# Taking 38 matmuls without a reader out of the second half of a gated cross-attention and mixture-of-experts block

## The chip, the cores and the metric

The kernel runs on one core of one Trainium2 chip. The metric is the device time of one execution in microseconds (us), as the median over several runs. A core has five engines that run their own instruction streams and meet through semaphores: TensorE (PE: matmuls, transposes), VectorE (DVE), ScalarE (ACT), GpSimd (POOL) and SyncE (SP, which issues DMA transfers). TensorE's clock has two levels, 1.2 and 2.4 GHz; the profile records which one was granted.

## The reference

Two gated residual layers over x of shape (4, 512, 256), in float32:

```python
x = x + tanh(g_xattn[0]) * xattn(layernorm(x), ctx, ctx)      # 16 heads of 16, relu features of 64
x = x + tanh(g_ffn[0])   * ffn(layernorm(x))

def xattn(query, key, value):                    # linear attention
    q, k, v = query @ Wq + bq, key @ Wk + bk, value @ Wv + bv          # split into heads
    qf, kf = relu(q @ Wf + bf), relu(k @ Wf + bf)
    kv = einsum('bshf,bshd->bhfd', kf, v)
    out = einsum('bshf,bhfd->bshd', qf, kv) / (einsum(qf, sum_s kf) + EPS)
    return out @ Wo + bo

def ffn(x):
    sh = ln(silu(x @ sw1.T + sb1) * (x @ sw2.T + sb2)) * s_ln_g + s_ln_b
    shared_out = sh @ sw3.T + sb3
    x_moe = x[index_b, index_t]                                        # 512 gathered rows
    expert_scores = sigmoid(x_moe @ eg_w.T + eg_b)                     # 8 experts
    top1 = argmax(expert_scores + exp_bias)
    weights = softmax([sigmoid(x_moe @ sg_w.T + sg_b), expert_scores[top1]])
    z = ln(silu(x_moe @ ew1[e].T + eb1) * (x_moe @ ew2[e].T + eb2)) * sel_ln_g + sel_ln_b
    expert_out = (z @ ew3[e].T + eb3)[top1]
    return shared_out.at[index_b, index_t].set(weights[0] * shared_out[index] + weights[1] * expert_out)
```

## The kernel before

A batch of 512 tokens is one unit of work, and there are four (NB = 4); tokens lie in four tiles of 128 (T = 4), the 256 features in two halves (KD = 2). Each engine has its instructions written out by hand in one order, and semaphores (`wait_ge`) hold it where it needs another. There is no planner: what stands first in an engine's function runs first.

Products that need accuracy are made of three float32r products each (`mm3`, lines 366 to 370), of a high and a low part of each operand. ScalarE writes the high part, VectorE or POOL the low part by a subtraction; a product waits for both. A transpose on TensorE is a matmul with `ident_sb`.

TensorE's stream has three parts. First, thirty products of zeros and the attention passes: `attention(0)` and a loop over batches 1 to 3 (lines 552 to 557). Second, the feed-forward layer on all batches, written out from line 605: `ffn_up(b, n)` and `up_again(b)` (16 and 32 products of 256 columns, with a bias product in bf16 in front of each sum), `z_t(b)` (four transposes of the normalised hidden rows), `ffn_down(b, ...)`, between them `out_proj(NB - 1, ...)` of the last batch's attention and `rows_t(n, ...)`, the transposes of the next batch's rows. Third, from line 632, the experts on the gathered rows: transposes of `xgn`, 16 gate products of 9 columns (line 640), then `expert_up`, masks, and `expert_down`.

In the second part the helper `keep_busy(n)` (line 547) stands at five places, with 10, 8, 8, 6 and 6 products. Each is a bf16 product of 128 rows with 256 columns from `ones3` and `bias3` into one half of `bank[5]`, which nothing reads before it is written again. They carry no semaphore. In order, they stand ahead of `out_proj(NB - 1)` (which waits for `aT_ready`, the low part by VectorE), `up_again(3)` (`rows_lo_ready`, VectorE), `ffn_down(2)` (`zT_ready`, POOL's `z_low(2)`, line 1512), the transposes of `xgn` (`xgn_ready`, ScalarE), and the gate products (`xg_full`, ScalarE's copies, line 925).

Of the kernel before, what the change touches and what calls it, by code (L numbers as in the profile page):

```python
# [31 lines left out]
def flamingo_block(nc, x, ctx_t, w_q, w_k, w_v, w_o, w_f_diag, rows_a, rows_b, cols, sw12, sw3, w_gate, ew, eb, index,  # L32
# [33 lines left out]
    with ExitStack() as ctx:  # L66
        def sb(name, shape, dt=F32):
            return ctx.enter_context(nc.sbuf_tensor(name, shape, dt))
# [25 lines left out]
        ones3 = sb("ones3", [P, P], BF16)  # L94
        bias3 = sb("bias3", [P, 2 * H + D], BF16)
# [107 lines left out]
        bank = [ctx.enter_context(nc.psum_tensor(f"bank{i}", [P, 512], F32)) for i in range(8)]  # L203
# [4 lines left out]
        def halves(b):  # L208
            return b[:].rearrange("p (t d) -> p t d", t=2)
# [155 lines left out]
        def _(pe):  # L365
# [14 lines left out]
            def transposes(src, dst, k, done):  # L380
                for t in range(T):
                    last = pe.transpose(dst[:, t * P:(t + 1) * P], src[:, t, k * P:(k + 1) * P], ident_sb[:])  # L382
                last.then_inc(done, 1)
# [14 lines left out]
            def out_proj(b, dsts):  # L398

                pe.wait_ge(aT_ready, 2 * b + 2)  # L400
                for n, dst in enumerate(dsts):
                    for t in (2 * n, 2 * n + 1):
                        for k in range(KD):
                            last = mm3(halves(dst)[:, t % 2, :], cut(aT2, ALL, k, tok(t)), cut(wo2, ALL, k),
                                       k == 0, k == KD - 1)
                    last.then_inc(pe_wo, 1)
# [137 lines left out]
                    last = pe.transpose(quarters(bank[0])[:, n, :], kvs[:, n, :], ident_sb[:])  # L544
                last.then_inc(pe_kvt, 1)

            def keep_busy(n):

                for _ in range(n):
                    pe.matmul(halves(bank[5])[:, 0, :], ones3[:], bias3[:, 0:256], start=True, stop=True)  # L550

            pe.wait_ge(kvd_zero, 1)
            zero_products(30)
# [19 lines left out]
            def up_again(b):  # L573
                if b < 2:
                    pe.wait_ge(xnT_ready, 2 * NB + 2 * b + 2)
                else:
                    pe.wait_ge(rows_lo_ready, KD * (b - 1))
                for n in range(2):
                    pe.wait_ge(hz_ready, 2 * b - 1 + n)
                    ffn_up(b, n)  # L580

            def z_t(b):
                if b:
                    pe.wait_ge(z_hi, b)
                pe.wait_ge(zn_ready, 4 * b + 4)
                for t in range(T):
                    last = pe.transpose(bank[4][:, t * P:(t + 1) * P], zn2[b % 2][:, t, :], ident_sb[:])
                last.then_inc(pe_zt, 1)

            def ffn_down(b, first_bank):  # L590
                pe.wait_ge(zT_ready, b + 1)
                if b < 2:
                    pe.wait_ge(x1_ready, 2 * NB)
                else:
                    pe.wait_ge(hz_ready, 2 * NB)
                for n in range(2):
                    if b:
                        pe.wait_ge(yo_ready, 2 * b - 1 + n)
                    for t in (2 * n, 2 * n + 1):
                        dst = halves(bank[first_bank + n])[:, t % 2, :]  # L600
                        bias(dst, R_SB + 2 * H)
                        last = mm3(dst, cut(zT2[b % 2], ALL, tok(t)), cut(sw3_2, ALL), False, True)
                    last.then_inc(pe_y, 1)
# [8 lines left out]
            spread(NB - 1)  # L612
            rows_t(NB + 1, True, (bank[0], bank[1]))
            pe.wait_ge(at_ready, T * NB)
            keep_busy(10)
            out_proj(NB - 1, (bank[2], bank[3]))
            rows_t(NB + 2, True, (bank[0], bank[1]))
            up_again(1)
# [2 lines left out]
            ffn_down(0, 2)  # L621
            rows_t(NB + 3, True, (bank[0], bank[1]), last_batch=True)
            z_t(1)
            keep_busy(8)
            up_again(3)
            ffn_down(1, 2)
            z_t(2)
            keep_busy(8)
            ffn_down(2, 6)
            keep_busy(6)  # L630

            pe.wait_ge(xgn_ready, 1)
            for k in range(KD):
                transposes(xgn, bank[k], k, pe_xgt)
            keep_busy(6)
            pe.wait_ge(xg_full, KD)
            pe.wait_ge(in_wg, 16)
            for t in range(MT):
# [1040 lines left out]
```

## Time and profile before

| | |
|---|---|
| median of 3 runs | 210.35 us (209.52 to 211.44) |
| the profiled execution, its own time | 211.27 us |
| its span | 209.4 us |
| mean granted clock of TensorE in it | 0.961 of 2.4 GHz |
| TensorE matmuls, busy | 182.5 us (87%), 2056 instructions |
| VectorE, ScalarE, POOL, busy | 129.9, 105.8, 120.4 us (62%, 51%, 57%) |

The span is the time from the first to the last instruction that the profile shows; times in the text are counted from its start. Matmuls are pipelined, so a matmul's own duration is longer than the distance to the next one in a dense run; the distance of their starts is their price. A granted clock of 1.00 is 2.4 GHz, 0.50 is 1.2 GHz.

### The profile page before, as it was taken

The numbers are of one execution on the slowest core, as the hardware profiler recorded it, in microseconds if no ns is written. First come the engines' busy times: TensorE is split into PE (matmuls) and PEld (weight loads), VectorE is DVE, ScalarE is ACT, GpSimd is POOL, SyncE is SP. The second block draws the span as 40 slices with busy tenths as digits, with TensorE's granted clock in tenths as the row PEclk, the third lists the DMA queues.
The fourth block names the chain that finished last, engine by engine and source line by source line (L and its number), as shares of the span: only waits on it lengthen the run. The fifth ranks groups of instructions, "written<-read, shape, count | busy, mean of one in ns | idle before, by whom it ended". The sixth has DMA issues, their size and how long they took to land.

```text
span 209.4 us, 5243 instructions
## 1 busy us (share of the span) xinstructions
PE 182.5 (87%) x2056; PEld 140.1 (67%) x2056; DVE 129.9 (62%) x350; ACT 105.8 (51%) x211; POOL 120.4 (57%) x156
## 2 busy tenths in 40 slices
PE   7879899989999999999978999678999999349580
PEld 5767657777677867788656988667766678237460
DVE  5768685796637574375844886783645778823500
ACT  4538693356924577264945478464465453050100
POOL 1023888978998399900673968734010245718961
PEclk9999999999999999999999999999799999958967
DMA  5999400270057000803000021503200200300010
GB/s 157 312 362 370 161 27 3 61 294 3 2 178 273 0 0 0 250 0 101 4 0 3 0 100 41 162 0 133 68 3 0 78 24 0 99 2 0 28 52 25
DMA packets 12113, 17.68 MB, mean 84 GB/s; under 512 B 1192, under 2 KB 9512, under 8 KB 12096
## 3 DMA queue, kind: packets, MB, share of 16 engines
q1 hardware_dynamic: 11200, 15.77, 22.8%
q0 software_dynamic: 608, 1.58, 2.4%
q8 instruction: 10, 0.16, 0.3%
q10 hardware_dynamic: 288, 0.12, 0.2%
q14 instruction: 7, 0.06, 0.1%
HBM read 11.17 MB, written 4.72 MB: 76 GB/s over the span
## 4 chain that ended last, share of the span: by engine, by line
PE 61%; DVE 16%; ACT 6%; issue 5%; DMA 5%; POOL 5%; SPq 1%; DVEq 0%; POOLq 0%; ACTq 0%
PE bank L368 14%; PE bank L369 12%; PE bank L370 12%; PE bank L445 4%; PE bank L450 3%; PE bank L425 3%; DMA xs<-in_x 3%; PE bank L434 2%; DVE st L1022 2%; DVE xnT_lo L1016 2%; PE bank L417 2%; PE bank L382 2%; DVE ctx_lo L1016 2%; POOL qf L1600 1%; DMA qf<-out,gidx 1%
## 5 line engine op out<-in xcount | busy, mean ns | idle before, releaser
L784 ACT ACTIVATE kf<-bank 128x512 f32<-128x512 f32 x24 | 12.6, 601 | 9.2 <-PE bank L417 9.2
L790 ACT ACTIVATE qf<-bank,cols_sb 128x512 f32<-128x512 f32 x24 | 14.7, 686 | 5.0 <-PE bank L425 5.0
L1438 POOL TENSOR_TENSOR ews_lo<-ew_st,ews_hi 128x512 fp32r<-128x512 f32 x12 | 15.1, 1286 | 1.3 <-ACT ews_hi L801 0.8
L1334 DVE SCALAR_TENSOR_TENSOR at<-bank,oh,at 128x256 f32<-128x256 f32 x28 | 13.6, 484 | 3.0 <-PE bank L370 1.4
L1424 POOL TENSOR_SCALAR xn<-xs,nm_cur,rs_cur 128x256 f32<-128x256 f32 x8 | 5.3, 678 | 15.4 <-PE bank L382 15.4
L368 PE MATMUL bank<-ews_hi,kT_hi 128*128 128x512 f32 x32 | 14.2, 442 | 0.0
L1512 POOL TENSOR_TENSOR ctx_lo<-kTf,ctx_hi 128x512 fp32r<-128x512 f32 x4 | 5.2, 1293 | 14.8 <-ACT ctx_hi L895 14.6
L370 PE MATMUL bank<-ews_lo,kT_hi 128*128 128x512 f32 x32 | 13.1, 411 | 0.0
L369 PE MATMUL bank<-ews_hi,kT_lo 128*128 128x512 f32 x32 | 13.1, 410 | 0.0
L773 ACT ACTIVATE ctx_hi<-at 128x512 fp32r<-128x512 f32 x8 | 4.6, 624 | 15.0 <-DVE at L1148 15.0
L562 PE MATMUL bank<-bias,ones 128*128 128x256 bf16 x32 | 9.0, 282 | 3.6 <-POOL ctx_lo L1512 2.0
L368 PE MATMUL bank<-wo_hi,ctx_hi 128*128 128x256 f32 x32 | 9.4, 294 | 1.6 <-DVE ctx_lo L1016 1.6
L382 PE MATMUL bank<-ident_sb,xn 128*128 128x128 f32 x64 | 9.3, 280 | 1.1 <-DVE xn L1090 1.1
L1022 DVE BATCH_NORM_STATS2 st<-xs 128x6 f32<-128x256 f32 x28 | 9.8, 414 | 0.3
L368 PE MATMUL bank<-ews_hi,ctx_hi 128*128 128x512 f32 x16 | 7.9, 494 | 2.3 <-issue 2.3
L1455 POOL TENSOR_TENSOR xs<-xs,tbo 128x1024 f32<-128x1024 f32 x4 | 9.5, 2388 | 0.6 <-DVE tbo L1095 0.6
L382 PEld LDWEIGHTS bank<-ident_sb,xn 128*128 128x128 f32 x64 | 6.9, 141 | 4.2 <-issue 2.3
L1148 DVE TENSOR_TENSOR at<-full,bank 128x256 f32<-128x256 f32 x16 | 5.7, 417 | 6.4 <-PE bank L461 6.4
L1424 POOL TENSOR_SCALAR xn<-x_cur,nm_cur,rs_cur 128x256 f32<-128x256 f32 x16 | 9.1, 581 | 1.0 <-POOL nm_cur L1413 1.0
L425 PE MATMUL bank<-qTf,wf_sb 32*128 32x512 f32 x64 | 9.1, 638 | 0.6 <-DVE kf L1161 0.5
L778 ACT ACTIVATE full<-bank 128x512 f32<-128x512 f32 x8 | 4.8, 598 | 9.4 <-PE bank L450 9.4
L368 PE MATMUL bank<-wv_hi,ctx_hi 128*128 128x256 f32 x32 | 9.3, 291 | 0.0
(244 smaller groups left out, 611.6 us busy)
## 6 DMA issues: line engine op xcount, KB each, us to landing
ew_st<-in_ew SPq DMA_DIRECT2D x4, 768.0 KB, 4.7
scratch_x<-xs SPq DMA_DIRECT2D x4, 512.0 KB, 4.3
out<-kf SPq DMA_DIRECT2D x4, 512.0 KB, 3.0
ctx_sb<-in_ctx_t SPq DMA_DIRECT2D x3, 512.0 KB, 6.3
xs<-in_x SPq DMA_DIRECT2D x1, 1536.0 KB, 12.3
x_cur<-xs SPq DMA_DIRECT2D x3, 512.0 KB, 6.6
ctx_sb<-in_ctx_t SPq DMA_DIRECT2D x2, 256.0 KB, 4.6
xs<-in_x SPq DMA_DIRECT2D x1, 512.0 KB, 6.7
```

Of the source, the lines that this page charges most:

```text
L368: pe.matmul(dst, lhs[0], rhs[0], start=start, stop=False)
L369: pe.matmul(dst, lhs[1], rhs[0], start=False, stop=False)
L370: return pe.matmul(dst, lhs[0], rhs[1], start=False, stop=stop)
L382: last = pe.transpose(dst[:, t * P:(t + 1) * P], src[:, t, k * P:(k + 1) * P], ident_sb[:])
L425: pe.matmul(bank[2 + g][:], wf_sb[strip(g), :], qTf[strip(g), c, :], start=True, stop=True)\
L784: act.activation(kf_flat[:, j * 512:j * 512 + 512], bank[2 + g][:], ACT.Relu).then_inc(kf_act, 1)
L790: act.activation(qf[:, j, :], bank[2 + g][:], ACT.Relu, bias=col(C_BF)).then_inc(qf_act, 1)
L1022: last = dve.bn_stats(st[:, t, :], src(t))
L1334: last = dve.scalar_tensor_tensor(acc, halves(bank[j])[:, r, :], oh[:, t, u:u + 1], addend, ALU.mult, ALU.add)
L1424: pool.tensor_scalar(xn[:, t, :], src[:, t, :], nm_cur[:, t:t + 1], rs_cur[:, t:t + 1], ALU.add, ALU.mult).then_inc(xn_ready, 1)
L1438: pool.tensor_tensor(ew2[1][:, b * ECB + n, :], ew_st[:, n, :], ew2[0][:, b * ECB + n, :].bitcast(F32), ALU.subtract).then_inc(ew_lo, 1)
L1455: pool.tensor_tensor(xs[:, rows, :], xs[:, rows, :], bc(tbo[:], T), ALU.add).then_inc(xb_ready, 1)
```

## The change

The helper `keep_busy` and its five calls go. The products of zeros at the beginning (`zero_products`) stay, and so do all waits and the order of everything else.

```diff
-            def keep_busy(n):
-
-                for _ in range(n):
-                    pe.matmul(halves(bank[5])[:, 0, :], ones3[:], bias3[:, 0:256], start=True, stop=True)
...
             pe.wait_ge(at_ready, T * NB)
-            keep_busy(10)
             out_proj(NB - 1, (bank[2], bank[3]))
             rows_t(NB + 2, True, (bank[0], bank[1]))
             up_again(1)
...
             rows_t(NB + 3, True, (bank[0], bank[1]), last_batch=True)
             z_t(1)
-            keep_busy(8)
             up_again(3)
             ffn_down(1, 2)
             z_t(2)
-            keep_busy(8)
             ffn_down(2, 6)
-            keep_busy(6)
 
             pe.wait_ge(xgn_ready, 1)
             for k in range(KD):
                 transposes(xgn, bank[k], k, pe_xgt)
-            keep_busy(6)
             pe.wait_ge(xg_full, KD)
             pe.wait_ge(in_wg, 16)
```

## Rows read from the trace of the kernel before

**Rows 1.** The page, part 2: granted clock in 40 equal slices, in tenths.

```profile
PEclk9999999999999999999999999999799999958967
```

**Rows 2.** The chain that ended last: start us, us, engine, output, line.

```profile
114.13 1.30 DVE ctx_lo L1016 x2
...
132.26 1.21 DVE kT_lo L1016 x2
...
140.93 1.29 POOL ctx_lo L1512
...
144.34 0.67 PE bank L550 x6
...
145.98 0.60 ACT full L925
```

**Rows 3.** Time line of TensorE about the first ten: start us, us, instruction, idle before.

```profile
111.86 1.09 PE L382 MATMUL bank<-ident_sb,xn 128*128 128x128 f32 x8
113.49 1.27 PE L550 MATMUL bank<-bias,ones 128*128 128x256 bf16 x10 [0.54 <-DVE at L1148]
115.48 0.39 PE L368 MATMUL bank<-wo_hi,ctx_hi 128*128 128x256 f32 x1 [0.72 <-DVE ctx_lo L1016]
```

**Rows 4.** Time line of TensorE about the first eight.

```profile
130.43 0.63 PE L587 MATMUL bank<-ident_sb,x_cur 128*128 128x128 f32 x4 [0.36 <-ACT x_cur L872]
130.90 1.04 PE L550 MATMUL bank<-bias,ones 128*128 128x256 bf16 x8
133.51 0.28 PE L562 MATMUL bank<-bias,ones 128*128 128x256 bf16 x1 [1.58 <-DVE kT_lo L1016]
```

**Rows 5.** Time line of TensorE about the second eight.

```profile
138.77 0.60 PE L587 MATMUL bank<-ident_sb,kf 128*128 128x128 f32 x4
139.20 1.04 PE L550 MATMUL bank<-bias,ones 128*128 128x256 bf16 x8
142.26 0.28 PE L562 MATMUL bank<-bias,ones 128*128 128x256 bf16 x1 [2.02 <-POOL ctx_lo L1512]
```

**Rows 6.** Time line of TensorE about both sixes.

```profile
144.18 0.83 PE L550 MATMUL bank<-bias,ones 128*128 128x256 bf16 x6
144.85 1.04 PE L382 MATMUL bank<-ident_sb,xs 128*128 128x128 f32 x8
145.72 0.82 PE L550 MATMUL bank<-bias,ones 128*128 128x256 bf16 x6
```

**Rows 7.** Time line of TensorE about the last pause.

```profile
196.63 0.40 PE L370 MATMUL bank<-ews_lo,ctx_hi 128*128 128x512 f32 x1
198.99 0.47 PE L368 MATMUL bank<-ews_hi,ctx_hi 128*128 128x512 f32 x1 [1.95 <-issue]
199.30 0.39 PE L369 MATMUL bank<-ews_hi,ctx_lo 128*128 128x512 f32 x1
199.53 0.39 PE L370 MATMUL bank<-ews_lo,ctx_hi 128*128 128x512 f32 x1
...
200.48 0.63 PE L370 MATMUL bank<-ews_lo,ctx_hi 128*128 128x512 f32 x1
200.91 0.63 PE L368 MATMUL bank<-ews_hi,ctx_hi 128*128 128x512 f32 x1
```

**Rows 8.** Stretches: length, busy us (count) of PE, PEld, DVE, ACT, POOL, granted clock, DMA.

```profile
148.00:150.00 2.00, 2.00 (x10) 1.68 (x10) 1.33 (x6) 1.19 (x4) 0.00 (x0) 0.67 0.00 0
150.00:152.00 2.00, 2.00 (x9) 1.05 (x8) 1.22 (x8) 0.13 (x1) 0.00 (x0) 0.50 0.00 0
152.00:154.00 2.00, 2.00 (x9) 1.23 (x10) 0.40 (x2) 0.72 (x4) 0.00 (x0) 0.97 0.03 8
...
198.00:200.00 2.00, 1.01 (x4) 0.86 (x5) 0.33 (x1) 0.00 (x0) 1.58 (x2) 0.97 0.00 0
200.00:202.00 2.00, 2.00 (x6) 1.56 (x5) 0.00 (x0) 0.00 (x0) 1.75 (x2) 0.50 0.01 4
202.00:204.00 2.00, 1.56 (x4) 0.75 (x3) 0.40 (x1) 0.00 (x0) 0.97 (x1) 0.67 0.31 111
```

## Prediction, made before the changed kernel ran

> **What bounds the kernel now.** I read the clock line of the page first, then the chain of waits around the five places where products without a reader stand, then the time line of TensorE (PE) at each place, and last the two stretches near the end in which the granted clock is low.
>
> The clock line shows full clock almost everywhere until slice 27 (each slice is 209.4 / 40 = 5.2 us), a 7 in the slice after it, and low digits in the last tenth of the span [rows 1]. So PE holds its upper level, 2.4 GHz, through the whole passes of attention and through the feed-forward stage in which the 38 products stand, and loses it later. Those later falls show what a fall costs. The stretches from 148 to 154 and from 198 to 204 both go from 1.00 to 0.50 and back. The shares 0.67, 0.50 and 0.97 of one mean (0.33 + 0.50 + 0.03) x 2 / 0.5 = 3.4 us at the lower level, 1.2 GHz, and 0.97, 0.50 and 0.67 of the other mean the same 3.4 us [rows 8]. Products of 512 columns start 0.23 us apart at the upper level (199.30, 199.53) and 0.43 us apart at the lower (200.48, 200.91) [rows 7]. In 3.4 us at 0.43 PE does 7.9 of them, which take 1.84 us at 0.23. One such fall, where PE sets the pace, costs 3.4 - 1.84 = **1.56 us**.
>
> The second reading is what went before the fall at 199.8. PE finished full-rate products that began at 196.63, waited 1.95 us, began again at 198.99, and was slow about 0.8 us later [rows 7]. A pause of 1.95 us between dense work at the upper level was enough there. It is not always: 1.58 us before 133.51 [rows 4] and 2.02 us before 142.26 [rows 5] went without a fall at once, both with eight products without a reader just ahead of them.
>
> **The change, part by part.** Nothing is added or moved; 38 matmuls and their weight loads go, none of which carries a semaphore. All waits remain where they are.
>
> *First ten*, 113.49 to 114.76. They stand between the wait for the normalised rows on VectorE and the wait for the low half, which VectorE delivers at 114.13 + 1.30 = 115.43 [rows 2]; out_proj follows at 115.48 after 0.72 us of idle [rows 3]. Their work hides wholly in that wait, so taking them out gives 0. PE's pause grows to 115.48 - (111.86 + 1.09) = 2.53 us.
>
> *First eight*, 130.90 to 131.94. up_again(3) starts at 133.51, when VectorE has the last low rows (132.26 + 1.21 = 133.47) [rows 2, 4]. Gain 0; the pause becomes 133.51 - (130.43 + 0.63) = 2.45 us.
>
> *Second eight*, 139.20 to 140.24. ffn_down(2) starts at 142.26, when POOL is through with the low half of the hidden rows (140.93 + 1.29 = 142.22) [rows 2, 5]. Gain 0; the pause becomes 142.26 - (138.77 + 0.60) = 2.89 us.
>
> *First six*, from 144.18. They lie between ffn_down(2) and the transposes of the gathered rows, and the chain of waits passes through them with 0.67 us [rows 2]. The transposes start at 144.85, and could start when the first of the six did: 144.85 - 144.18 = 0.67 us earlier [rows 6]. These rows were ready earlier, since no wait stands before 144.85. That is the direct gain: **-0.67 us**, passed on to the gate and the experts behind it.
>
> *Last six*, 145.72 to 146.54. They run while ScalarE copies the transposes (to 145.98 + 0.60 = 146.58) [rows 2, 6]. Gain 0; with both sixes gone PE idles here about 0.9 us.
>
> The trace has no run of these stages without the products, so the price of the three longer pauses must be bounded. Below: none of them makes the clock fall, 0 us. Above: all three do, and each stretch at the lower level lasts as long as those of rows 8, 3 x 1.56 = 4.68 us. What stands behind each pause is work that PE issues without a break and that the next engine waits for: 24 products of out_proj, then the run from 133.51 to the transposes that end at 139.37, then ffn_down(2) from 142.26 to 144.18. So nothing hides a slower PE, save partly behind the third, whose products last only 1.92 us, with the transposes after them. I take the value by the nearest row, the 1.95 us pause that lost the clock: all three new pauses are longer, by 0.50 to 0.94 us. Against that stand the 2.02 us that kept it for the moment. A fall also makes the work after it longer and denser, which should bring the clock back, and shifts what follows. I take two falls of the three: **+3.12 us**.
>
> The fall that is there already at 148.7 should stay: the gate still has 16 tiny products before the experts, now after even less work. I put no difference on it, and bounds of one fall either way (-1.56 to +1.56), the same for the one at 199.8, whose place shifts with everything before.
>
> Sum: -0.67 + 3.12 = +2.45 us. The profiled execution took 211.27 us (209.4 of span and 1.87 around it), 0.92 over the median of the three runs, 210.35; its own sum is 213.7. I carry the difference to the median: **212.8 us**.
>
> **The rivals.** *The clock holds in all three pauses.* Then only the six products on the chain count: 210.35 - 0.67 = 209.7 us, not slower than before. For it: 2.02 us of idle was passed without a fall at once, and the earlier passes show full clock without any such filler [rows 1]. Against it: the 1.95 us pause at the end. It decides on whether 2.45 to 2.89 us of nothing on PE keep the clock. By the Trainium skill, page "TensorE: Matmul & The Clock Gate", section "Why this matters for your kernels", it is longer gaps than any of these three that should be avoided between bursts; by that rule alone this rival would win. The trace does not bear that rule out, since it lost the clock after 1.95 us.
>
> *One fall only*, most likely behind the longest pause, at ffn_down(2): -0.67 + 1.56 = +0.89, 211.2 us. For it: the third pause is the longest and has only four transposes in front of it since ffn_down(1); the other two are closer to the pauses that were passed. Against it: they still exceed the one that was not.
>
> *Three falls, or one that lasts twice as long* since the work behind it is again broken by a wait: -0.67 + 4.68 = +4.01, 214.4 us. For it: each fall delays the next stage, so that work moves about the later pauses, which themselves don't shrink.
>
> *That the products don't cover anything* (all hidden, no clock kept by them) would be the first rival with its price.
>
> **How the numbers follow.** Two falls: 0.40, 212.8 us. One fall: 0.26, 211.2. Three: 0.18, 214.4. None: 0.16, 209.7. A fall more or less near the end adds 1.56 us of spread to each, so within one case a time can differ as the three runs of before do (209.52 to 211.44). The range is 210.3 to 214.6: it leaves out most of the no-fall case and the upper edge of the three-fall case, near 2 in 10. About 1% (2.1 us) is what a measurement of this kernel can tell from no change. The forecast of +2.45 lies just beyond it, so I count three quarters of the two-fall case and most of the three-fall case as slower, with a little of the one-fall case: 0.50. Faster by over 1% needs no new fall and one of the old ones gone (-0.67 - 1.56 = -2.23): 0.04. The rest is within 1%: 0.46.
>
> **What would show it.** In the profile after, the idle before out_proj, up_again(3) and ffn_down(2) should be about 2.5, 2.5 and 2.9 us; the granted clock should be near 0.50 for some 3.4 us in two of the three places, with products of 256 columns nearly twice as far apart; and the transposes of the gathered rows should follow ffn_down(2) directly. Full clock to the gate would make the forecast wrong towards 209.7; a lower clock all the way from 133 to 152 would make it wrong towards 214.4 or above.

## The result and the profile after

The changed kernel took 214.91 us at the median (213.13 to 217.15, six executions) against 210.55 us of before (209.52 to 211.77, six beside it); the ratio is 1.0175, with a 95% interval of 1.0126 to 1.0225. Run again beside before on another occasion it gave 1.0114 (1.0072 to 1.0155). The change makes the kernel slower: the mean of all its 16 executions is 214.45 us, that of the 69 executions of before beside the experiments 210.94 us, a difference of 3.5 us.

The ratios leave out executions more than 1.5% above the fastest of their kernel, but on this one core those are executions with more time at half clock (in before 18.1 us against 14.5 on the mean), which is the very thing at issue, so beside each ratio I give the mean over all executions. Each execution comes with its span and its mean granted clock, from which the time at half clock is 2 x (1 - clock) x span: 2 x 0.039 x 209.4 = 16.3 us in the profiled execution of before, 2 x 0.064 x 212.9 = 27.3 us in that of after.

The page of after, part 2, in place of [rows 1]: slices are now 5.3 us long.

```profile
PEclk9999999999999999999999999696769999959966
```

Counted from 0, slice 25 (a 6) and slices 27 to 29 are low where before there was one 7. The stretches of after, with the columns of [rows 8] (granted clock third from the end), place them:

```profile
134.00:136.00 2.00, 2.00 (x14) 1.89 (x13) 1.89 (x9) 0.69 (x3) 1.32 (x3) 0.64 0.48 165
136.00:138.00 2.00, 2.00 (x11) 1.91 (x10) 0.74 (x2) 1.22 (x4) 1.54 (x4) 0.50 0.00 0
...
144.00:146.00 2.00, 2.00 (x15) 1.86 (x14) 0.75 (x1) 0.03 (x1) 1.21 (x2) 0.70 0.53 180
146.00:148.00 2.00, 1.79 (x9) 1.39 (x7) 0.75 (x1) 0.77 (x2) 0.00 (x0) 0.50 0.09 32
148.00:150.00 2.00, 1.52 (x14) 1.52 (x14) 0.99 (x2) 2.00 (x5) 0.00 (x0) 0.94 0.69 234
150.00:152.00 2.00, 2.00 (x10) 1.39 (x10) 1.29 (x7) 1.04 (x4) 0.00 (x0) 0.91 0.00 0
152.00:154.00 2.00, 1.48 (x7) 0.95 (x7) 1.11 (x7) 0.60 (x3) 0.00 (x0) 0.50 0.00 0
154.00:156.00 2.00, 2.00 (x6) 1.21 (x4) 0.40 (x2) 0.17 (x2) 0.00 (x0) 0.50 0.00 0
156.00:158.00 2.00, 2.00 (x7) 1.34 (x7) 0.48 (x1) 0.76 (x2) 0.00 (x0) 0.50 0.00 0
158.00:160.00 2.00, 2.00 (x8) 1.21 (x7) 1.75 (x4) 1.38 (x3) 0.64 (x1) 0.88 0.00 0
```

By the same sum as for [rows 8], (0.36 + 0.50) x 4 = 3.4 us are at half clock from 134.5, (0.30 + 0.50 + 0.06) x 4 = 3.4 us from 144.6, and (0.09 + 0.50 + 0.50 + 0.50 + 0.12) x 4 = 6.8 us from 151.6. Two falls are new, and the third, which before lasted 3.4 us [rows 8], is twice as long. The time line of TensorE (PE) in after at the places of [rows 3 to 6]:

```profile
111.46 1.09 PE L382 MATMUL bank<-ident_sb,xn 128*128 128x128 f32 x8
115.18 0.36 PE L368 MATMUL bank<-wo_hi,ctx_hi 128*128 128x256 f32 x1 [2.62 <-DVE ctx_lo L1007]
115.37 0.28 PE L369 MATMUL bank<-wo_hi,ctx_lo 128*128 128x256 f32 x1
115.49 0.28 PE L370 MATMUL bank<-wo_lo,ctx_hi 128*128 128x256 f32 x1
...
133.19 0.28 PE L558 MATMUL bank<-bias,ones 128*128 128x256 bf16 x1 [2.45 <-DVE kT_lo L1007]
...
135.74 0.41 PE L370 MATMUL bank<-sw12s_lo,kT_hi 128*128 128x256 f32 x1
135.95 0.41 PE L368 MATMUL bank<-sw12s_hi,kT_hi 128*128 128x256 f32 x1
...
139.99 0.60 PE L583 MATMUL bank<-ident_sb,kf 128*128 128x128 f32 x4
143.49 0.28 PE L558 MATMUL bank<-bias,ones 128*128 128x256 bf16 x1 [2.90 <-POOL ctx_lo L1503]
...
145.67 0.41 PE L370 MATMUL bank<-sw3s_lo,ctx_hi 128*128 128x256 f32 x1
145.88 1.91 PE L382 MATMUL bank<-ident_sb,xs 128*128 128x128 f32 x8
148.48 1.95 PE L631 MATMUL bank<-wg_sb,full 128*128 128x9 f32 x16 [0.69 <-ACT full L916]
```

The three pauses are 2.62, 2.45 and 2.90 us long, and end with the same releasers as before. The clock held behind the first in this execution: products start 0.12 us apart in out_proj (115.37, 115.49). The second and third did: 0.21 us apart in up_again(3) (135.74, 135.95), and the eight transposes at 145.88 take 1.91 us where those of [rows 6] take 1.04.

### The profile page after: what moved, and what is told of

Same layout as the page of the kernel before. It is cut to its first block, busy times and chain, and to the rows that moved or that the text cites. A ratio compares the mean times of both kernels' runs of the same rounds, so it can differ in the third digit from the quotient of the medians.

```text
span 212.9 us, 5168 instructions
## 1 busy us (share of the span) xinstructions
PE 181.8 (85%) x2018; PEld 139.6 (66%) x2018; DVE 129.6 (61%) x350; ACT 106.1 (50%) x211; POOL 120.4 (57%) x156
## 3 DMA queue, kind: packets, MB, share of 16 engines
q1 hardware_dynamic: 11200, 15.77, 22.3%
## 4 chain that ended last, share of the span: by engine, by line
PE 57%; DVE 16%; ACT 9%; issue 6%; POOL 4%; DMA 4%; SPq 1%; ACTq 0%; DVEq 0%; POOLq 0%
PE bank L368 13%; PE bank L369 11%; PE bank L370 11%; PE bank L445 4%; PE bank L450 3%; DMA xs<-in_x 3%; PE bank L425 3%; DVE st L1013 2%; DVE xnT_lo L1007 2%; PE bank L382 2%; PE bank L417 2%; PE bank L434 2%; DVE ctx_lo L1007 2%; ACT qf L781 2%; POOL qf L1591 1%
## 5 line engine op out<-in xcount | busy, mean ns | idle before, releaser
L1429 POOL TENSOR_TENSOR ews_lo<-ew_st,ews_hi 128x512 fp32r<-128x512 f32 x12 | 15.1, 1283 | 1.3 <-ACT ews_hi L792 0.8
L368 PE MATMUL bank<-ews_hi,kT_hi 128*128 128x512 f32 x32 | 14.5, 452 | 0.0
L558 PE MATMUL bank<-bias,ones 128*128 128x256 bf16 x32 | 9.5, 296 | 5.4 <-POOL ctx_lo L1503 2.9
L1415 POOL TENSOR_SCALAR xn<-xs,nm_cur,rs_cur 128x256 f32<-128x256 f32 x8 | 5.3, 677 | 15.4 <-PE bank L382 15.4
```

Of the source, the lines that this page charges most:

```text
L368: pe.matmul(dst, lhs[0], rhs[0], start=start, stop=False)
L558: pe.matmul(dst, ones3[:], bias3[:, at_:at_ + 256], start=True, stop=False)
L1415: pool.tensor_scalar(xn[:, t, :], src[:, t, :], nm_cur[:, t:t + 1], rs_cur[:, t:t + 1], ALU.add, ALU.mult).then_inc(xn_ready, 1)
L1429: pool.tensor_tensor(ew2[1][:, b * ECB + n, :], ew_st[:, n, :], ew2[0][:, b * ECB + n, :].bitcast(F32), ALU.subtract).then_inc(ew_lo, 1)
```

## The experiments

All kernels are written as the number of products at the five places, in order: before is 10, 8, 8, 6, 6 and the change 0, 0, 0, 0, 0. None leaves out any part of the computation.

**One eight alone, 0, 8, 0, 0, 0** (the change, but the eight products ahead of up_again(3) stay).

> The changed kernel with the eight products ahead of up_again(3) put back, the other four places empty. Theory (the clock, place by place): the first fall of the trace after (from 134.5 us, where the products before it came 1.54 us later by its end) does not occur, the second (at ffn_down(2)) does; 1.5 us less than the changed kernel, so a ratio of about 1.010 to before. Rival (the loss comes from the long half-clock stretch over the first expert products alone, which the two missing sixes cause): that stretch stays 6.8 us long, and the ratio stays near 1.017. Rival (not the clock at all): no stretch changes its clock, and the time is that of the changed kernel.

Ratio 1.0011 (0.9956 to 1.0065); mean of ten executions 211.79 us, with 19.4 us at half clock on the mean (before beside it 15.1). Eight products get back 2.7 of the 3.5 us by the means, more than the expected 1.5 us. In its trace up_again(3) has full clock, and the falls lie elsewhere:

```profile
116.00:118.00 2.00, 2.00 (x12) 2.00 (x12) 1.60 (x8) 0.00 (x0) 2.00 (x2) 0.52 0.00 0
118.00:120.00 2.00, 2.00 (x13) 2.00 (x13) 0.66 (x1) 0.11 (x1) 1.68 (x4) 0.63 0.04 8
...
134.00:136.00 2.00, 1.66 (x14) 1.58 (x14) 0.94 (x3) 0.00 (x0) 1.92 (x3) 1.00 0.91 305
...
144.00:146.00 2.00, 2.00 (x11) 1.81 (x11) 0.75 (x1) 0.00 (x0) 0.89 (x2) 0.50 0.40 135
```

At 134 the clock is 1.00, in the unfilled ffn_down(2) at 144 it is 0.50, and now out_proj, whose ten products are missing as well, is at 0.52. The rival that puts all loss on a long stretch over the experts falls: both sixes are missing here, and that stretch is 3.4 us, from 150 to 154 at a mean clock of 0.57.

**The other eight alone, 0, 0, 8, 0, 0.**

> The changed kernel with the eight products ahead of ffn_down(2) put back, the other four places empty. Theory: the fall in up_again(3) stays (1.54 us), the one in ffn_down(2) and the transposes behind it (1.30 us) does not occur; ratio about 1.011. Rival (loss from the experts' stretch alone, by the missing sixes): ratio near 1.017 and a low stretch of 6.8 us over the first expert products. Rival (not the clock): the time of the changed kernel.

Ratio 1.0088 (1.0033 to 1.0142), between the theory's 1.011 and before; the mean over ten executions, 213.85 us (24.1 us at half clock), is nearer to the changed kernel. One execution of 220.21 us with 37.5 us at half clock weighs in it. The profiled one, 211.45 us, is among the fastest, and has full clock in up_again(3), whose pause is not filled, but a fall in out_proj: so a fall behind a given pause is a matter of the execution, and this kernel tells the places apart only by its mean.

**Both eights, 0, 8, 8, 0, 0.**

> Both eights kept, the ten and both sixes out. Theory: no fall before the gate, and the six that stood on the chain are saved (0.67 us); with the experts' low stretch as short as before (3.4 us) a ratio of 0.997, with a long one (6.8 us) 1.005. Rival (the experts' stretch is lengthened by the missing sixes alone): full clock up to the gate, but a low stretch of 6.8 us behind it, ratio 1.005. Rival (the ten cover something): a fall in out_proj, at 115 to 118 us, and 1.5 us more, ratio 1.004 to 1.012.

Ratio 1.0045 (0.9986 to 1.0105), mean 212.56 us, 22.3 us at half clock. By the trace the third rival holds: out_proj runs at half clock for the whole 6 us from 114 on. The theory's own sign is missing as well: 3.4 us are at half clock from 144.7 on, behind the pause ahead of ffn_down(2) although its eight products are there. Against the kernel with the first eight alone (211.79 us) the second eight bring nothing here, and alone they bring 0.6 us of the change's loss; what they are worth on the mean is not shown.

```profile
114.00:116.00 2.00, 1.30 (x6) 1.33 (x7) 1.82 (x6) 1.69 (x4) 1.82 (x3) 0.50 0.00 0
116.00:118.00 2.00, 2.00 (x11) 2.00 (x11) 1.00 (x7) 0.00 (x0) 2.00 (x2) 0.50 0.03 8
118.00:120.00 2.00, 2.00 (x12) 2.00 (x11) 0.49 (x1) 0.00 (x0) 1.66 (x5) 0.50 0.00 0
```

**No first six, 10, 8, 8, 0, 6**, the only one that stands on the chain of waits:

```diff
             ffn_down(2, 6)
-            keep_busy(6)
```

> The kernel before without the six products between ffn_down(2) and the transposes of the gathered rows; ten, eight, eight and the last six stay. Theory: 0.67 us less, ratio 0.997, no new fall before the gate. Rival (this six holds the clock through transposes and gate): a fall that begins before the gate, or a longer one over the experts, 0.9 to 1.8 us, ratio 1.001 to 1.006.

Ratio 0.9959 (0.9903 to 1.0014), mean 210.58 us against 210.99, 15.4 us at half clock against 15.1. The time line shows the gain at its place:

```profile
143.99 0.28 PE L370 MATMUL bank<-sw3s_lo,ctx_hi 128*128 128x256 f32 x1
144.11 1.04 PE L382 MATMUL bank<-ident_sb,xs 128*128 128x128 f32 x8
...
147.77 0.50 PE L368 MATMUL bank<-ews_hi,kT_hi 128*128 128x512 f32 x1
```

The transposes start 0.12 us after the last product of ffn_down(2), and the first expert product comes at 147.77; before, six products stood between [rows 6]. There is full clock up to the gate, as the theory has it; over the experts this execution had 6.8 us at half clock, which is the rival's sign, though not its time. The interval does not exclude 1.

**No ten, 0, 8, 8, 6, 6.**

> The kernel before without the ten products ahead of out_proj; eight, eight, six and six stay. The first four runs showed a low stretch of 3.4 to 6.8 us that begins in out_proj (114 to 117 us) wherever the ten were missing and the first eight kept. Theory now (the ten keep the clock too): such a stretch in most runs, its products on the chain, 1 to 1.6 us more than before on the mean, ratio 1.005 to 1.008, mean time at half clock 18 to 19 us instead of 15.1. Rival (the forecast's two places alone matter, the ten hide in a wait): no fall in out_proj, ratio 1.000.

Ratio 0.999 (0.994 to 1.004), which is the rival's number; mean 211.82 us against 210.91, 15.9 us at half clock against 14.6. The profiled execution has the fall:

```profile
116.21 0.55 PE L368 MATMUL bank<-wo_hi,ctx_hi 128*128 128x256 f32 x1 [2.62 <-DVE ctx_lo L1015]
116.56 0.41 PE L369 MATMUL bank<-wo_hi,ctx_lo 128*128 128x256 f32 x1
116.77 0.42 PE L370 MATMUL bank<-wo_lo,ctx_hi 128*128 128x256 f32 x1
```

The pause is 2.62 us, to the hundredth that of the changed kernel, where products then started 0.12 us apart; here it is 0.21. The clock falls there in some executions and not in others. What the ten are worth on the mean, about 0.9 us by all executions and nothing by the ratio, is not settled.

**No last six, 10, 8, 8, 6, 0.**

> The kernel before without the six products ahead of the gate; all others stay. Theory (this six keeps little, the gate's fall is there anyway): ratio 0.998 to 1.002, mean time at half clock 15 to 16 us. Rival (it shortens the experts' low stretch): that stretch 6.8 us instead of 3.4 in the trace, ratio 1.004 to 1.009, 17 to 18.5 us at half clock.

Ratio 1.0033 (0.999 to 1.0077), mean 211.16 us against 210.91, 17.1 us at half clock against 14.6. The time at half clock is the rival's, the ratio lies between; its profiled execution has full clock over gate and experts altogether. Inconclusive.

**Sixteen late products, 10, 8, 8, 0, 6**, with

```diff
             z_expert_t(3)
             expert_down(2)
+            keep_busy(16)
             expert_down(3)
```

> The kernel before without the first six, and sixteen products of the same kind put between expert_down(2) and expert_down(3), in the last pause of 1.95 us. Theory (work in a pause keeps the clock): the last fall, at 199.8 us, is gone, its 1.56 us and the six's 0.67 us are saved, ratio 0.989 to 0.994 (0.997 without the filler's part). Rival (the late pause's fall comes from POOL's late low half and would not be kept by fillers, or the fillers push expert_down(3) back): ratio 0.997 to 1.001 and a low stretch as before.

Ratio 0.9842 (0.9773 to 0.9911), median 208.15 us over four executions (207.67 to 208.61), 8.5 us at half clock: faster than before and than the changed kernel. The time line, in place of [rows 7]:

```profile
195.18 0.40 PE L370 MATMUL bank<-ews_lo,ctx_hi 128*128 128x512 f32 x1
195.42 1.92 PE L550 MATMUL bank<-bias,ones 128*128 128x256 bf16 x16
197.53 0.47 PE L368 MATMUL bank<-ews_hi,ctx_hi 128*128 128x512 f32 x1 [0.20 <-issue]
197.84 0.39 PE L369 MATMUL bank<-ews_hi,ctx_lo 128*128 128x512 f32 x1
198.07 0.40 PE L370 MATMUL bank<-ews_lo,ctx_hi 128*128 128x512 f32 x1
...
200.17 0.40 PE L370 MATMUL bank<-ews_lo,ctx_hi 128*128 128x512 f32 x1
```

The sixteen take 1.92 us of the pause and leave 0.20 us idle, and the last twelve products start 0.23 us apart to the end, where [rows 7] show 0.43 from 200.48 on. The gain, 1.6%, is more than the 1.1% at most that was expected; this execution also has no fall over the experts, so part of it may be owed to that. The mean says the same: time at half clock is 6.9 us below that of the kernel without the first six (15.4 us), which issues the same instructions up to the sixteen, and the late fall is only 3.4 us of it. The rest, over four executions, has no cause shown here.

**The same with eight ahead of the gate and five more, 10, 8, 8, 0, 8**

```diff
             expert_up(0, 0)
+            keep_busy(5, 4)
```

(the second number is the bank).

> The same with eight instead of six products ahead of the gate and five more behind the first expert product, into another bank. Theory: the fall over the first expert products (148.6 us) grows shorter or goes as well; 0.6 to 1.0 us less than the kernel with the late filler alone, ratio 0.985 to 0.991. Rival (the 16 gate products of 9 columns lose the clock whatever stands about them): the low stretch over the experts stays at 3.4 us or more and the ratio is that of the kernel with the late filler alone, or 0.5 us more for the five products.

Ratio 0.9847 (0.9773 to 0.992), mean 208.88 us, 11.0 us at half clock. Nothing is gained over the kernel with the late sixteen alone; of the two the rival's number fits. Its low stretch is not where the rival had it: the profile shows full clock over the experts, and 3.4 us at half clock from 144.0 to 147.4, ahead of the gate.

**The changed kernel again.**

> The changed kernel itself (the helper left in the text without a call), to have more executions of it beside before on one chip. Theory (the clock): mean time at half clock 24 to 28 us against 15 of before, ratio 1.013 to 1.020. Rival (the first profile caught a rare long stretch over the experts, and the usual loss is that of two falls alone): the stretch over the first expert products as short as before (3.4 us), ratio 1.007 to 1.011.

Ratio 1.0114 (1.0072 to 1.0155), just above the rival's range and below the theory's; mean 214.24 us and 24.8 us at half clock, as the theory has it. Its profile repeats the first: 3.4 us at half clock from 135, 3.4 from 145.5, and 6.8 over the experts. So the long stretch is no rare event, which was the rival's reason; the next kernel, with the same instructions up to the last pause, had 3.4 us there.

**Late products alone, 0, 0, 0, 0, 0 and sixteen late.**

> The changed kernel with the sixteen late products between expert_down(2) and expert_down(3) and no others. Theory (a pause filled keeps the clock wherever it lies, and the early and the late falls do not depend on each other): 1.5 to 2.5 us less than the changed kernel, ratio to before 1.003 to 1.010, full clock in the last 12 products. Rival (the clock is kept late only if it was kept early too): the last products at half clock as before, ratio that of the changed kernel.

Ratio 1.0046 (0.9991 to 1.0101), within the theory's range; mean 213.14 us and 22.4 us at half clock, 1.1 us less than the changed kernel beside it, where 1.5 to 2.5 were expected. The last products run at full clock, and all three early pauses lost it:

```profile
116.00:118.00 2.00, 2.00 (x11) 2.00 (x11) 1.25 (x8) 0.34 (x1) 1.82 (x3) 0.50 0.00 0
...
136.00:138.00 2.00, 2.00 (x11) 1.91 (x10) 1.50 (x8) 0.64 (x2) 1.17 (x3) 0.50 0.24 80
...
146.00:148.00 2.00, 2.00 (x11) 1.81 (x11) 0.75 (x1) 0.00 (x0) 0.79 (x2) 0.50 0.30 98
...
200.00:206.00 6.00, 5.38 (x31) 3.79 (x29) 1.36 (x3) 0.00 (x0) 4.95 (x7) 1.00 0.01 2
```

In this one execution the clock fell at the three empty pauses and held at the filled one.

**Both sixes out, 10, 8, 8, 0, 0 and sixteen late.**

> Ten, both eights and the late sixteen; both sixes out. Theory (the last six keep little): as fast as the kernel with the last six as well, ratio 0.982 to 0.988, mean time at half clock 8 to 11 us. Rival (the last six shorten the low stretch over gate and experts): 0.8 to 1.6 us more, ratio 0.989 to 0.993, a low stretch of 3.4 us or more between 144 and 156 us in most executions.

Ratio 0.9846 (0.9782 to 0.991), as the theory has it; but the mean, 209.25 us and 12.9 us at half clock, lies 1.1 us above that of the kernel that keeps the last six, nearer the rival, and its profiled execution has two low stretches of 3.4 us, from 143.5 and from 150.5. With six executions against four the last six stay undecided here too.

**All profiles together.** The thirteen profiles, before and the change included, can be counted by whether the pause ahead of a stage holds products, and whether the granted clock falls in that pause or in the stage behind it (for ffn_down(2), up to the gate):

```
stage behind the pause   clock fell, pause filled   clock fell, pause empty
out_proj                        0 of 6                     5 of 7
up_again(3)                     0 of 9                     3 of 4
ffn_down(2)                     3 of 9                     4 of 4
expert_down(3)                  0 of 4                     8 of 9
```

So products in a pause go with the clock kept, 3 falls of 28 against 20 of 24, but neither is certain. The three falls behind a filled pause (0, 8, 8, 0, 0; 10, 8, 8, 0, 8 + 5 + 16 late; 10, 8, 8, 0, 0 + 16 late) all stand in kernels without the first six.

**All kernels together.** The 169 executions of these kernels, before included, lie on a line of time against time at half clock: 205.4 us + 0.354 x time at half clock, with a correlation of 0.93. By kernel:

```
kernel                      executions   mean us   us at half clock
before                          69        210.94        14.9
10, 8, 8, 0, 6                  10        210.58        15.4
10, 8, 8, 6, 0                  10        211.16        17.1
0, 8, 8, 6, 6                   10        211.82        15.9
0, 8, 0, 0, 0                   10        211.79        19.4
0, 8, 8, 0, 0                   10        212.56        22.3
0, 0, 8, 0, 0                   10        213.85        24.1
0, 0, 0, 0, 0 (the change)      16        214.45        25.4
0, 0, 0, 0, 0 + 16 late         10        213.14        22.4
10, 8, 8, 0, 0 + 16 late         6        209.25        12.9
10, 8, 8, 0, 8 + 5 + 16 late     4        208.88        11.0
10, 8, 8, 0, 6 + 16 late         4        208.14         8.5
```

The change adds 25.4 - 14.9 = 10.5 us at half clock; at 0.354 that is 3.7 us, less the 0.67 of the six, 3.0 of the 3.5 us measured.

## Why the prediction was right in direction, and what was off

The mechanism of the forecast's main term was right, the size of the sum too small: 212.8 us forecast, 214.91 us measured at the median, above the range, which ended at 214.6 (by the ratio, 1.0175 of 210.35, it is 214.0, inside it), or +2.45 forecast and +3.5 by the spans of the two profiled executions (212.9 against 209.4). The terms can be read from the starts of the same work in both traces.

*Two falls of three pauses, +3.12.* From the start of up_again(3) to the transposes behind ffn_down(1) it was 139.99 - 133.19 = 6.80 us, before 138.77 - 133.51 = 5.26 [rows 4, 5]: +1.54 for the first fall, forecast 1.56. From ffn_down(2) to the gate it was 148.48 - 143.49 = 4.99, before 4.36 (the gate's row of before stands below): +0.63 with the six gone, so 0.63 + 0.67 = 1.30 for the second, which forecast had at 1.56 and as partly covered. Together 2.84. That two of the three fall was right for this profile and its repetition; the changed kernel with the late sixteen lost the clock at all three, so the number two is partly luck of the execution.

*The six on the chain, -0.67.* Right as to place: transposes follow ffn_down(2) at once (145.67, 145.88). The gain of the kernel that lacks them alone, 0.41 us by the means, is not outside the noise.

*The other products at 0.* Their work did hide: the three pauses end by the same releasers. What they were worth lay in the clock of the work behind them, as the forecast's second term has it.

*The fall over the experts, 0 with bounds of 1.56 either way.* This step failed. The gate, the first expert product and the fourth bias product of the experts stand in the trace of before at

```profile
146.62 1.95 PE L640 MATMUL bank<-wg_sb,full 128*128 128x9 f32 x16
148.51 0.66 PE L368 MATMUL bank<-ews_hi,kT_hi 128*128 128x512 f32 x1
...
159.65 0.38 PE L659 MATMUL bank<-eb3p,ohT 24*128 24x512 bf16 x1
```

and the last two of these in that of after at

```profile
150.36 0.50 PE L368 MATMUL bank<-ews_hi,kT_hi 128*128 128x512 f32 x1
...
163.32 0.38 PE L650 MATMUL bank<-eb3p,ohT 24*128 24x512 bf16 x1
```

From the first expert product to the fourth bias product it took 163.32 - 150.36 = 12.96 us, before 159.65 - 148.51 = 11.14: **+1.82 us**, since the stretch lasted 6.8 us and not 3.4. The forecast had named a stretch that lasts twice as long, but behind the pauses, not here, and gave it 0.18 together with a third fall. The trace of before already had one of that length, which the forecast's reading of the clock line ("low digits in the last tenth") passes over; the 5 in slice 35 lies ahead of the last tenth:

```profile
182.00:184.00 2.00, 0.00 (x0) 0.00 (x0) 0.76 (x2) 0.11 (x1) 1.02 (x3) 0.71 0.19 68
184.00:186.00 2.00, 0.00 (x0) 0.00 (x0) 0.00 (x0) 2.00 (x6) 0.00 (x0) 0.50 0.00 0
186.00:188.00 2.00, 1.97 (x5) 1.60 (x6) 1.06 (x4) 0.98 (x3) 0.57 (x2) 0.50 0.00 0
188.00:190.00 2.00, 2.00 (x7) 1.58 (x6) 0.00 (x0) 0.00 (x0) 1.69 (x4) 0.59 0.00 0
```

That is (0.29 + 0.50 + 0.50 + 0.41) x 4 = 6.8 us, from 182.8 on, and PE stands idle until 186.03. So 3.4 us for every fall was too narrow a price by the trace that the forecast had. What makes the stretch over the experts long is open: it was long in both profiles of the change and in that without the first six, short in five kernels that lack both sixes (0, 8, 0, 0, 0; 0, 0, 8, 0, 0; 0, 8, 8, 0, 0; 0, 0, 0, 0, 0 + 16 late; 10, 8, 8, 0, 0 + 16 late), so the sixes alone do not set it. The other four (0, 8, 8, 6, 6; 10, 8, 8, 6, 0; and 10, 8, 8, 0, 6 and 10, 8, 8, 0, 8 + 5, both with 16 late) had none there.

The remainder, -0.32 + 0.01 - 0.01 - 0.17, is the earlier start of up_again(3) (133.19 for 133.51; the work ahead of the first pause already starts earlier, at 111.46 for 111.86, so this is no effect of the change), the wait between (139.99 to 143.49, before 3.49 us), the gate, and the tail. The sum is 1.54 + 0.63 + 1.82 - 0.49 = 3.50.

*The argument by the nearest row,* that a pause longer than 1.95 us loses the clock, gave the right choice for a reason that does not hold alone: all seven kernels without the ten have the same pause of 2.62 us ahead of out_proj, and five lost the clock there, while after and its repetition kept it; the kernel 0, 0, 8, 0, 0 passed the last pause, 1.99 us there, at full clock. The length of a pause by itself does not decide. The rival by the Trainium skill's rule (page "TensorE: Matmul & The Clock Gate", section "Why this matters for your kernels"), by which all three pauses are short enough, does not hold here: the clock fell behind 2.45 and 2.90 us.

## What to carry to other kernels

Work without a reader in a wait is not free to take out just because it hides: ask what PE's clock does behind the pause that is left, price each fall from a stretch at half clock in the same trace (here 1.3 to 1.8 us for each 3.4 us more at half clock), and count the falls further on as well as those in the pauses. The same count shows where filler is missing: sixteen products in the last pause kept the clock there in all four profiles that have them, and the changed kernel was 1.1 us faster with them by the means of ten executions each, which is less than their spread; with the six on the chain out they took 1.6% off before, of which the forecast prices explain 2.23 us, or 1.1%. Where executions differ by whole stretches at half clock, one profile shows what can happen and not how often; compare the mean clock of all executions.

## What the runs showed that was not expected

One kernel's own spread is largely the clock: before had from 10.7 to 19.8 us at half clock in its 69 executions, and took 208.5 to 212.91 us. And a microsecond at half clock cost 0.354 us over all kernels, less than the 1.56 / 3.4 = 0.46 of dense work, as some of such time lies where PE waits or does not set the pace.
